# Reordered queues in an eight-core state-space, feed-forward and attention kernel: weight parts, decays and clock-holding products

## What was changed

Even cores, all four lists: on VectorE the fourth weight part's high half (C.wh3) goes from behind M.dx to behind S.su1, and N.bhi from ahead of A.u0 to behind A.scan0; on GpSimd C.wl3 goes ahead of S.cut; on ScalarE A.dec0 goes ahead of N.sx0 and N.sz1; on TensorE N.xp goes behind A.B0, A.C0 and S.sum, and A.sum1 behind A.B5. Odd cores: VectorE jumps after 23 steps, ahead of P.re0, and P.bdr moves behind the three M.ch steps; ScalarE's P.sl moves behind M.re0; on TensorE the three products of C.warm103 become six, three more stand behind C.count, and four (C.warm104) behind A.fv0.

```diff
 FIRST "pe"
-C.warm2 M.xp C.warm6 M.dt1 M.dt0 C.warm1 C.warm4 N.px1 S.C N.px0 N.pz1 N.xp A.B0 A.C0 S.sum A.B1 N.pz0 A.C1 A.B2 S.out A.C2 A.B3
-A.C3 A.sum0 A.B4 S.fm0 N.dt1 N.dt0 A.C4 S.fv0 A.sum1 A.B5 A.C5 C.warm107 C.count A.B6 A.sum2 S.gp1 S.vp0 S.gp0 A.C6 S.vp1 A.sum3
+C.warm2 M.xp C.warm6 M.dt1 M.dt0 C.warm1 C.warm4 N.px1 S.C N.px0 N.pz1 A.B0 A.C0 S.sum N.xp A.B1 N.pz0 A.C1 A.B2 S.out A.C2 A.B3
+A.C3 A.sum0 A.B4 S.fm0 N.dt1 N.dt0 A.C4 S.fv0 A.B5 A.sum1 A.C5 C.warm107 C.count A.B6 A.sum2 S.gp1 S.vp0 S.gp0 A.C6 S.vp1 A.sum3
 FIRST "act"
-S.exps M.ab1 M.ab0 M.re1 M.se M.re0 M.sl N.sx1 C.rest2 N.sx0 N.sz1 A.dec0 A.cc0 A.dec1 A.dec2 C.rest3 N.sz0 A.cc1 A.dec3 A.cc2
+S.exps M.ab1 M.ab0 M.re1 M.se M.re0 M.sl N.sx1 C.rest2 A.dec0 N.sx0 N.sz1 A.cc0 A.dec1 A.dec2 C.rest3 N.sz0 A.cc1 A.dec3 A.cc2
 FIRST "dve"
-C.pick C.aneg C.conv S.norm C.wh0 C.wl0 S.bhi S.bdr S.blo C.wh1 M.norm S.re1 S.re0 S.dl S.dx S.sd0 S.sd1 C.wh2 S.su1 M.bdr M.bhi
-M.blo S.su0 S.ss0 S.ss1 M.dl S.sg1 S.sg0 M.dx C.wh3 N.bhi A.u0 A.scan0 S.y1 A.u1 A.keep0 S.y0 A.scan1 S.yz A.keep1 A.u2 N.blo
+C.pick C.aneg C.conv S.norm C.wh0 C.wl0 S.bhi S.bdr S.blo C.wh1 M.norm S.re1 S.re0 S.dl S.dx S.sd0 S.sd1 C.wh2 S.su1 C.wh3 M.bdr
+M.bhi M.blo S.su0 S.ss0 S.ss1 M.dl S.sg1 S.sg0 M.dx A.u0 A.scan0 N.bhi S.y1 A.u1 A.keep0 S.y0 A.scan1 S.yz A.keep1 A.u2 N.blo
 FIRST "pool"
-S.pad M.hist C.wl1 C.wl2 S.cut C.wl3 A.g0 A.g1 A.pa0 A.g2 A.pa2 A.g3 T.bd1 A.g4 A.pa4 A.g5 A.g6 A.pa6 T.qpad A.g7 B.g0 B.pa0
+S.pad M.hist C.wl1 C.wl2 C.wl3 S.cut A.g0 A.g1 A.pa0 A.g2 A.pa2 A.g3 T.bd1 A.g4 A.pa4 A.g5 A.g6 A.pa6 T.qpad A.g7 B.g0 B.pa0
 SECOND "pe"
-C.warm103 B.sum A.sum C.count B.out A.out B.fm0 A.fm0 B.fv0 A.fv0 B.vp0 B.gp0 B.gp1 B.vp1 A.gp1 A.vp1 A.gp0 A.vp0 B.vp2 B.vp3
+C.warm106 B.sum A.sum C.count C.warm103 B.out A.out B.fm0 A.fm0 B.fv0 A.fv0 C.warm104 B.vp0 B.gp0 B.gp1 B.vp1 A.gp1 A.vp1 A.gp0
 SECOND "act"
-C.aexp P.sq P.ln M.sq P.rs M.ln M.rs P.sx0 P.sx1 M.sx0 M.sx1 M.sz0 P.ab0 M.sz1 P.ab1 P.se P.sl M.re0 M.ab0 M.ab1 M.re1 M.se
+C.aexp P.sq P.ln M.sq P.rs M.ln M.rs P.sx0 P.sx1 M.sx0 M.sx1 M.sz0 P.ab0 M.sz1 P.ab1 P.se M.re0 P.sl M.ab0 M.ab1 M.re1 M.se
 SECOND "dve"
-C.pick C.aneg C.conv P.norm P.cv0 M.norm P.cv4 P.cv1 P.cv5 P.cv2 P.cv6 P.cv3 P.cv7 M.cv4 M.cv5 M.cv6 M.cv7 P.bdr M.ch3 M.ch4
+C.pick C.aneg C.conv P.norm P.cv0 M.norm P.cv4 P.cv1 P.cv5 P.cv2 P.cv6 P.cv3 P.cv7 M.cv4 M.cv5 M.cv6 M.cv7 M.ch3 M.ch4 P.bdr
 M.ch5 P.bhi P.blo P.re0 P.re1 M.bdr M.bhi M.blo P.dl P.R0 P.dx P.R1 M.dl M.dx X.u1 X.u0 P.acc0 X.scan0 P.acc1 P.acc2 X.scan1
...
-NEAR = {"pe": 27, "act": 24, "dve": 28, "pool": 10}
+NEAR = {"pe": 27, "act": 24, "dve": 23, "pool": 10}
```

More of the change, by code:

```diff
@@ L108 @@
 X.C10 X.B11 X.C11 X.B12 X.sum9 P.B14 X.sum10 X.C12 X.B13 P.B15 X.sum11 X.C13 X.B14 X.sum12 X.C14 X.B15 X.C15 X.sum13 X.sum14
-C.warm103 B.sum A.sum C.count B.out A.out B.fm0 A.fm0 B.fv0 A.fv0 B.vp0 B.gp0 B.gp1 B.vp1 A.gp1 A.vp1 A.gp0 A.vp0 B.vp2 B.vp3
-B.gp3 B.gp2 A.vp3 A.gp3 A.gp2 A.vp2 B.h0 B.h3 B.h2 A.h0 B.hh0 A.h3 A.h2 B.hh2 B.hh3 A.hh0 B.dn0 A.hh3 A.hh2 B.fm1 A.dn0 B.fv1
-A.fm1 A.fv1 B.vp5 B.gp5 B.gp4 B.vp4 A.vp5 B.gp7 B.vp7 A.gp5 B.vp6 B.gp6 A.vp4 A.gp4 A.vp7 A.gp7 A.vp6 A.gp6 B.h4 B.h7 B.h6 A.h4
-A.h7 A.h6 B.hh4 A.hh4 B.hh7 A.hh7 B.hh6 A.hh6 B.dn1 A.dn1
+C.warm106 B.sum A.sum C.count C.warm103 B.out A.out B.fm0 A.fm0 B.fv0 A.fv0 C.warm104 B.vp0 B.gp0 B.gp1 B.vp1 A.gp1 A.vp1 A.gp0
+A.vp0 B.vp2 B.vp3 B.gp3 B.gp2 A.vp3 A.gp3 A.gp2 A.vp2 B.h0 B.h3 B.h2 A.h0 B.hh0 A.h3 A.h2 B.hh2 B.hh3 A.hh0 B.dn0 A.hh3 A.hh2
+B.fm1 A.dn0 B.fv1 A.fm1 A.fv1 B.vp5 B.gp5 B.gp4 B.vp4 A.vp5 B.gp7 B.vp7 A.gp5 B.vp6 B.gp6 A.vp4 A.gp4 A.vp7 A.gp7 A.vp6 A.gp6
+B.h4 B.h7 B.h6 A.h4 A.h7 A.h6 B.hh4 A.hh4 B.hh7 A.hh7 B.hh6 A.hh6 B.dn1 A.dn1
 """,
     "act": """
-C.aexp P.sq P.ln M.sq P.rs M.ln M.rs P.sx0 P.sx1 M.sx0 M.sx1 M.sz0 P.ab0 M.sz1 P.ab1 P.se P.sl M.re0 M.ab0 M.ab1 M.re1 M.se
+C.aexp P.sq P.ln M.sq P.rs M.ln M.rs P.sx0 P.sx1 M.sx0 M.sx1 M.sz0 P.ab0 M.sz1 P.ab1 P.se M.re0 P.sl M.ab0 M.ab1 M.re1 M.se
 X.cc0 M.sl P.E0 X.dec0 P.E1 X.dec1 P.E2 P.E4 X.dec2 X.dec3 P.E3 P.E6 X.cc1 C.rest0 P.E5 C.rest1 X.cc2 P.E7 X.dec4 C.rest2 X.cc3
```

## What the kernel has to compute

```python
x = x + mamba(layernorm(x))          # x: (4, 1024, 128) f32
x = x + ffn(layernorm(x))            # ternary weights, 128 -> 512 -> 512 -> 512 -> 128
x = x + attention(layernorm(x))      # only the first 16 tokens get more than the bias
x = x + ffn(layernorm(x))

def mamba(x):                        # 256 inner channels, 16 states
    xb, z = split(x @ W_in)
    xc = silu(conv4(xb) + conv_b)
    proj = xc @ W_xproj              # delta (8), B (16), C (16)
    delta = softplus(proj[..., :8] @ W_dt + b_dt)
    # for each token t, channel d, state s:
    h = exp(delta * A) * h + delta * B * xc
    y = sum_s(h * C) + D_param * xc
    return (y * silu(z)) @ W_out
```

## Where the time went without the edit

| what | value |
|---|---|
| time, median of 3 runs | 197.64 us (196.93 to 199.48) |
| profiled execution | 197.44 us, slowest core's span 195.6 us (core 5) |
| spans of cores 0 to 7 | 193.4, 191.9, 193.9, 194.1, 191.0, 195.6, 194.3, 189.2 us |
| busy on core 5 | TensorE 74%, VectorE 71%, ScalarE 57%, GpSimd 45% |
| mean of a ScalarE table load, core 5 | 1283 ns, x8 |
| granted TensorE clock, 137 to 142 us | 1.00, 0.66 and 1.00 of full speed on cores 3, 5 and 7; 0.79 to 1.00 on even cores |

### Profiler output for the unedited kernel

How to read it: one execution, slowest core, us unless ns; L and a number is a source line. 1 busy time by engine, 2 the same in 40 slices (tenths; PEclk the granted TensorE clock), 3 DMA queues, 4 the chain that set the end, 5 groups by cost and what they waited for, 6 DMA issues and landing times. The chain is left out here.

```text
span 195.6 us, 2036 instructions; the slowest of 8 cores (189.2 to 195.6 us)
## 1 busy us (share of the span) xinstructions
PE 144.9 (74%) x564; PEld 88.9 (45%) x564; DVE 138.1 (71%) x243; ACT 110.8 (57%) x195; POOL 88.6 (45%) x50
## 2 busy tenths in 40 slices
PE   4989889601549834995897665968889996799990
PEld 4334323100214312342442222435889994689990
DVE  0218974599999899999979999983896104894100
ACT  2144358579999865668615332004778647678520
POOL 1009993009999949999959947303000000000000
PEclk9999996655555965599679968799699999999999
DMA  4799200000000000000000000000000000000001
GB/s 106 175 277 304 92 0 0 7 7 0 0 0 2 0 0 0 2 0 0 3 0 0 0 0 0 0 0 0 2 5 0 0 3 0 0 0 3 0 4 57
DMA packets 1973, 5.13 MB, mean 26 GB/s; under 512 B 227, under 2 KB 867, under 8 KB 1956
## 3 DMA queue, kind: packets, MB, share of 16 engines
q1 hardware_dynamic: 1666, 4.76, 8.4%
q10 hardware_dynamic: 290, 0.16, 0.4%
HBM read 4.66 MB, written 0.26 MB: 25 GB/s over the span
## 5 line engine op out<-in xcount | busy, mean ns | idle before, releaser
L590 POOL TENSOR_TENSOR U<-U,cs 128x1024 f32<-128x1024 f32 x15 | 37.0, 2475 | 9.7 <-DVE U L1088 8.6
L1406 PE MATMUL PS<-U,M 128*128 128x512 f32 x64 | 39.4, 761 | 2.7 <-POOL U L590 1.7
L575 POOL TENSOR_TENSOR EP<-EP,one_role 128x1024 f32<-128x1024 f32 x14 | 33.0, 2369 | 13.6 <-ACT EP L753 13.5
L1088 DVE TENSOR_TENSOR_SCAN U<-A,state,PS 128x512 f32<-128x512 f32 x30 | 36.5, 1262 | 0.4
L1406 PE MATMUL PS<-front_rounded,pick 96*128 96x512 f32 x32 | 15.3, 568 | 14.1 <-DVE U L1088 13.8
L787 ACT ACTIVATE A<-front,a_neg 128x512 f32<-128x512 f32 x32 | 21.1, 712 | 6.0 <-DVE U L1088 6.0
L1406 PE MATMUL PS<-fb,WH 128*128 128x256 f32 x160 | 21.8, 288 | 3.5 <-DVE fb L1181 2.4
L1406 PEld LDWEIGHTS PS<-U,M 128*128 128x128 f32 x64 | 15.6, 246 | 18.7 <-issue 13.2
L1406 PE MATMUL PS<-one_role_rounded,pick 96*128 96x512 f32 x16 | 10.5, 667 | 17.7 <-DVE EP L1024 17.7
L1406 PE MATMUL PS<-fa,WH 128*128 128x256 f32 x160 | 22.3, 288 | 1.2 <-DVE fa_t L1187 1.0
L1406 PEld LDWEIGHTS PS<-fb,WH 128*128 128x128 f32 x160 | 20.3, 195 | 4.7 <-DVE fb L1181 3.2
(11 more groups left out here) (121 smaller groups left out, 196.3 us busy)
## 6 DMA issues: line engine op xcount, KB each, us to landing
U<-fmats SPq DMA_DIRECT2D x4, 640.0 KB, 9.4
M<-mats SPq DMA_DIRECT2D x1, 704.0 KB, 13.2
M<-mats SPq DMA_DIRECT2D x1, 360.0 KB, 3.6
x_extra<-extra SPq DMA_DIRECT2D x1, 256.0 KB, 2.9
x_own<-own SPq DMA_DIRECT2D x1, 256.0 KB, 2.7
outT<-EP SPq DMA_DIRECT2D x2, 128.0 KB, 2.7
w_in<-w_x SPq DMA_DIRECT2D x1, 128.0 KB, 3.8
t_rep<-rep SPq DMA_DIRECT2D x1, 128.0 KB, 12.7
```

The costliest lines, as they stand in the source:

```text
L575: ended(pool.tensor_tensor(EP[:, n % NE, :, :], EP[:, n % NE, :, :], FP.dx[:, :, :], ALU.mult), "P")
L590: ended(pool.tensor_tensor(u, u, cs[:, n % 2, :].unsqueeze(1).broadcast_to([P, DT, H]), ALU.mult), "X")
L1088: ended(dve.tensor_tensor_scan(U[:, n % NU, d, :], A[:, n % NA, d, :], inputs(n)[:, d, :], before(n, d), ALU.mult, ALU.add), "X")
L1406: return te.matmul(out, w, x, start=start, stop=stop, **kw)
```

## A guess before measuring

Both roles were taken to count, VectorE leading from about 44 us: odd core 5 195.6 - 1.7 = 193.9, even core 6 194.3 + 1.2 = 195.5, against a slowest core of 195.6, so no change: 197.5 us, range 195.7 to 199.3.

## Timing with the edit

The edit cost 1.7% of the run time.

| | kernel before | changed kernel |
|---|---|---|
| time, median of 4 runs each | 197.88 us (196.93 to 199.48) | 200.55 us (200.16 to 201.03) |
| ratio, 95% interval | | 1.0169 (1.012 to 1.0218) |
| even cores' spans, median | 194.1 us | 197.8 us |
| odd cores' spans, median | 192.4 us | 192.4 us |

The kernel is 1.7% slower, 3.05 us above the forecast and outside its range. Now and then the cores of one die run longer at a lower granted clock, and the ratios and medians of spans in this document leave such executions out. The medians of spans of the kernel before come from runs taken with the first experiments.

What follows compares the result with a forecast made beforehand.

Steps and rivals of the forecast that it cites:

- Two table loads of 1.28 us: Even cores' ScalarE: two more table switches, 2 x 1.28 us, partly absorbed by the 1.19 us wait ahead of N.sx0.
- the early gain: Even cores: A.scan0 about 2.4 us sooner; this ends at A.u2, which waits for A.B2 and so for A.cc1.
- the sum: Odd core 5 about 193.9 us, even core 6 about 195.5, against a slowest core of 195.6: no change, 197.5 us.
- The way to slower: Late A.u2 pushes table switches and products behind it; even cores lose 3 us, 199.6 us; over 2% slower held 0.06.
- A.scan0 loses a wait of 1.42 us: Even cores' VectorE: that wait and 0.8 us of C.wh3 ahead of A.scan0 go, about 2.4 us sooner.
- the jump: Odd cores' VectorE: its 2.22 us gap ahead of P.dl falls into existing waits; some 0.6 us left, about 0.1 at M.dl.
- the clock is worth up to 1.6: Core 5's TensorE, first feed-forward products: clock 0.66; if added products hold the clock, the core gains up to 1.6 us.
- Both roles count: Odd core 5 ends at 195.6 us and even core 6 at 194.3, so both kinds of core matter for the time.

## Looking back

### Why the prediction was wrong

**The main cause.** Two moves in the even cores' lists lose little or nothing measurable each and 1.7% together. (Times of steps below are in us after the start of C.wh2, the third weight part's cast on VectorE. A.uK and B.uK are VectorE's steps ahead of scan K; A.cc1 is the step of ScalarE that TensorE's A.B2 waits for, and A.u2 waits for A.B2; C.known is the small step of VectorE that takes the result of TensorE's C.count, and A.u6 stands right behind it.) A.dec0 ahead of N.sx0 and N.sz1 costs two more table loads on ScalarE, and with them A.cc1 comes 1.1 to 1.5 us later and A.u2 1.1 to 1.3 on cores 6 and 4. TensorE's pause ahead of A.B2 grows from 2.82 to 4.34 us on core 6, and its granted clock then stays at half until about 69 us instead of about 60. A.sum1 behind A.B5 takes work out of another pause: TensorE now idles 1.49 us ahead of A.B5, and only then runs A.sum1's four products, at half clock in 3.62 us instead of 1.94, directly in the way of the products of C.count. VectorE's C.known waits for these, and it comes 3.5 us later on core 6 (46.01 instead of 42.50) and 3.9 on core 4. The even cores' median span rises from 194.1 to 197.8 us.

That each of the two is needed is shown: with A.sum1 alone moved back the kernel took 0.9988 (0.9941 to 1.0034) of the time before, and with the swap alone, A.dec0 in its old place, 1.0026 (0.9988 to 1.0064). With A.dec0 alone moved back the even cores' median span fell from 197.8 to 194.3 us, though its time ratio, 1.0119 (1.0025 to 1.0213), rests on two executions. With 14 unread products in TensorE's pause ahead of A.B2 and seven more behind, A.dec0 and A.sum1 left in their new places, the kernel took 1.005 (1.0 to 1.01): the clock has a part in the loss. How far the longer pause sets the clock is less sure. Core 0 of the kernel before had the short pause (2.81 us), a long half clock (A.sum1 in 3.73 us) and C.known at 44.27, without loss at the end; with A.dec0 moved, and no filler products, A.sum1 ran mostly at half clock on all twelve even cores profiled (3.1 to 3.6 us), with A.dec0 and A.sum1 both in their old places on three of twelve.

**How much of it reaches the end.** At C.known the two delays just add up: on core 6 it came 2.65 us later than in the kernel before with A.sum1 alone moved back (A.dec0 in its new place) and 1.12 later with the swap alone, and 3.51 later with both moves (2.65 + 1.12 = 3.77). So what makes each of them harmless alone lies behind it. There, VectorE has three waits on TensorE that are there in some cases and not in others: 0.3 us ahead of A.u6 (where A.sum1 is behind A.B5), 1.2 to 1.4 us ahead of A.u7 and 1.5 to 1.9 us ahead of B.u6. A small one of 0.3 to 0.4 us ahead of B.u7 is left out of the table. Without any of them C.known to B.u7 takes 40.1 us (core 4 before; 40.1 to 40.3 with A.sum1 moved back), and B.u7 to the end another 84.

| kernel, core 6 | C.known | + free path | + A.u6 | + A.u7 | + B.u6 | = B.u7 |
|---|---|---|---|---|---|---|
| before | 42.5 | 40.1 | 0 | 1.2 | 1.7 | 85.5 (measured 85.6) |
| changed | 46.0 | 40.1 | 0.3 | 0 | 1.7 | 88.1 (88.2) |
| A.sum1 moved back | 45.15 | 40.1 | 0 | 0 | 0 | 85.3 (85.5) |
| swap alone | 43.6 | 40.1 | 0.3 | 0 | 1.8 | 85.8 (85.9) |

VectorE of core 6 in the kernel before, A.u7 and B.u6 with their waits:

```profile
72.75 1.29 DVE L1038 TENSOR_TENSOR PS<-front,PS 128x512 f32<-128x512 f32 x2 [1.20 <-PE PS L1406]
...
105.73 1.29 DVE L1038 TENSOR_TENSOR PS<-front,PS 128x512 f32<-128x512 f32 x2 [1.68 <-PE PS L1406]
```

So C.known may come 1.1 us later for nothing (the swap alone: A.u7's wait is gone in exchange) and even 2.7 us later for nothing where B.u6's wait is gone too. At 3.5 to 3.9 us later, with B.u6's wait of 1.72 to 1.83 us still there, the loss passes through. Over all 36 even cores profiled the border is sharp, whatever made C.known late: on the 27 with C.known at 45.8 or sooner the last instruction came 166.2 to 170.1 us after C.wh2 (once 171.3), and on the nine with C.known at 46.0 or later it came 172.1 us after it or later. Also on all 36, B.u6 waits where the four products of A's sums ahead of it took 3.15 to 3.58 us, in the main at half clock (3.27 on core 6 of the changed kernel), and does not where they took 1.88 at full clock (as with A.sum1 moved back). Why the clock is down in that stretch in one kernel and up in the other was not settled: the traces show where it is low, and no run here varied that stretch alone. Core 0 of the changed kernel has no such wait and takes 86.4 us from B.u7 to the end instead of 84; that too stays open.

**The steps one by one.**

- *Two table loads of 1.28 us, 1.19 us of them absorbed, make A.cc1 1.4 us late; the early gain ends at A.u2, and the even cores come out 1.2 us later, at 195.5.* This was right up to A.u2: A.cc1 came 1.1 us later on core 6 and 1.5 on core 4, and A.u2 at 27.06 instead of 25.97 (1.1 us) and at 27.18 instead of 25.87 (1.3 us). The step that failed is the one from A.u2 to the end, where 1.2 us was carried over unchanged: the sum stopped at A.u2. It priced neither what a longer pause does to TensorE's clock nor the swap of A.sum1 and A.B5, which it did not name at all. The measured loss of the even cores is 3.7 us in the median span.
- *The way to slower (a late A.u2 pushes the rest, the even cores lose 3 us, 199.6 us).* This was near what happened, but held for unlikely. What it lacked was a reason why a later pause should not take the delay up. Part of the reason is that the swap took A.sum1 out of such a pause, the one ahead of A.B5, and put it in front of C.count.
- *A.scan0 loses a wait of 1.42 us and the 0.8 us of C.wh3 ahead of it, and comes 2.4 us sooner.* These two terms make 2.2; A.scan0 came 19.31 - 17.56 = 1.75 us sooner on core 6. What C.wh3 costs in its new place was not priced: the cast took 2.62 us, not 0.82, beside GpSimd's subtraction C.wl2. The Trainium skill, page "SBUF — State Buffer", section "Who interferes with whom", says that a copy or cast of VectorE in its two-port mode and GpSimd share a pair of ports, held by whichever began first for its whole instruction; the trace agrees: the subtraction began first, at 26.84, and the cast, begun at 27.80, ended 0.68 us after it, a little less than its own 0.82. It did no harm: the early gain ends at A.u2 as forecast, and with the weight parts moved back the kernel was as slow (1.0153, 1.0043 to 1.0262, on two executions).
- *On odd cores the jump leaves 0.6 us at P.dl and 0.1 at M.dl, the clock is worth up to 1.6.* This held. On core 5 the gap of 2.22 us went and a wait of 1.53 us for P.sl came; counted from the start of its P.norm, P.dl came 0.64 us sooner and M.dl 0.12. The clock at 137 to 142 us rose from 0.66 to 1.00 and core 5 ended at 193.0 us, with 193.9 forecast. But the three other odd cores had 1.00 there without the added products, and with the odd cores' changes in place the odd cores' median span was 192.4 us as before (191.6 with them alone), so this gain did not show in the time.
- *Both roles count, with odd core 5 the slowest.* Seldom so. One profile had core 5 last, but over 38 later executions of the kernel before an even core was last in 34, and the odd cores' changes alone took 0.9996 (0.9951 to 1.0041) of the time. So the time follows the even cores, and their loss was seen in it almost in full (0.0169 of 197.9 us is 3.3 us).

### What to carry to other kernels

Price a reordering of queues as a whole: a step that is ready early and fills a pause of an in-order engine costs little there, and once it stands behind the wait it delays whatever follows, here with its four products at half clock. When a change lengthens a pause of TensorE, read the windows of the granted clock behind it and reprice all products up to where the clock is back, not only the first one; and read it on every core, for the same pause gave 1.94 us on one core and 3.73 on another. And follow a delay past the first join: here 1.1 to 2.7 us vanished in later waits and 3.5 did not, so look at the waits behind the join as well as at the sum of the delays. Ask several executions, not one profile, which core is last.

### What the runs showed of the hardware

- The half clock outlasts its pause, and the same pause can give a short or a long one. After 4.34 us of idle time TensorE ran at 0.50 from 52 to about 69 us on core 6, though it was busy for 6.51 of the 8 us from 60 to 68; after 2.82 us it was back at 1.00 by 60 on core 6 of the kernel before, but after 2.81 us it was at 0.50 from 52 to 60 and 0.75 from 60 to 68 on core 0 of the same execution. The Trainium skill, page "TensorE: Matmul & The Clock Gate", section "What's actually happening", calls the throttled state the default that activity lifts. The rows agree in that the clock was at half behind the idle times and back at full once TensorE had worked on (1.00 from 70 us on core 6 of the changed kernel).
- Filling one pause moved the fall of the clock to a later one. With 14 unread products ahead of A.B2 and seven more behind, the clock was 1.00 from 52 to 60 us and 0.70 from 60 to 68, with idles of 1.42 and 1.59 us in that stretch.
- A table load of ScalarE took 1.28 us and the next activation, where it waited for nothing else, started 0.01 to 0.02 us after it (38.45 + 1.28, then 39.75). The Trainium skill, page "ScalarE: Activation LUTs", section "What ACT_TABLE_LOAD costs", gives some 1283 ns for the load and about 1380 ns more for the drain; the first agrees, and of the second the rows show nothing, so the measurement decides.
- A cast of 128x1280 to fp32r took 0.82 us alone and 2.62 us beside a subtraction of the same size on GpSimd.
